# Remainders of the shared units moved from GpSimd to VectorE, rank sums in bf16, and the inverse of the places one matmul group earlier

### What is the reference?

```python
h = edge_filter(x)                                 # (8, 256, 256): 2048 tokens of 256 channels
h = layernorm(h + long_convolution(h))
xf = h.reshape(-1, 256)                            # here begins what the change touches
logits = relu(xf @ Wr1 + br1) @ Wr2 + br2          # 8 experts
gates = softmax(logits)
tg, ti = top_k(gates, 2)
tg = softmax(tg / 2)
out = silu(xf @ Ws1 + bs1) @ Ws2 + bs2             # the shared expert, for all tokens, I = 1024
for e in range(8):
    y = silu(xf @ We1[e] + be1[e]) @ We2[e] + be2[e]
    out = out + sum(tg * (ti == e)) * y
return layernorm(h + out)
```

### What does the change do?

GpSimd's `lo` goes; VectorE makes `h1_lo` of the first five units, in pieces placed between its routing steps. GpSimd only makes a bf16 copy of the two constant matrices of the rank sums, and moves rows. `both` is kept in bf16, and so are the rank sums' matmuls; the matmul that counts tokens per expert stays in float32. The inverse's 32 matmuls stand ahead of `g1(3)` instead of behind it. On VectorE `give(0)` and the sources stand ahead of the table of the slots' experts, and `w1l(1)`, `give(2)` and `xl(5)` stand ahead of `h1l(4)`.

```diff
@@ -677,8 +677,7 @@
     hrow, xT, small, eps_t, bank = (keep[k] for k in ("hrow", "xT", "small", "eps", "bank"))
     acc = hrow
     br2, b1_in, b2_rows = (keep[k] for k in ("br2", "b1_in", "b2_rows"))
-    RAMP, BEFORE, ONES = small[:, 4 * P:5 * P], small[:, EARLY:EARLY + P], small[:, EARLY + P:EARLY + 2 * P]
-    IDENT = small[:, 3 * P:4 * P]
+    RAMP, IDENT = small[:, 4 * P:5 * P], small[:, 3 * P:4 * P]
     END = EARLY + 2 * P + E * E
     UPTO = small[:, END - E * E:END].rearrange("p (e f) -> p e f", f=E)
     OWN = small[:, END:END + 1]
@@ -745,9 +744,11 @@
             return sb(name, list(shape), dt)
         logit, eq, key, rank = rt("logit"), rt("eq"), rt("key"), rt("rank")
         pick = rt("pick", (P, 2, TILES, E))
-        mine = rt("mine", (P, 2, TILES, E))
+        mine = odd[:, 26 * P:28 * P].rearrange("p (k t e) -> p k t e", k=2, e=E)
         best = [rt("best0", (P, TILES)), rt("best1", (P, TILES))]
-        both = rt("both")
+        both = rt("both", dt=BF16)
+        order_b = odd[:, 28 * P:29 * P].bitcast(BF16)
+        BEFORE, ONES = order_b[:, 0:P], order_b[:, P:2 * P]
         col, col2 = rt("col", (P, TILES)), rt("col2", (P, TILES))
         gate_w = rt("gate_w", (P, 2, TILES))
         rev = rt("rev", (P, E))
@@ -772,7 +773,7 @@
         s_b1t, s_b1c = sem("s_b1t"), sem("s_b1c")
         s_soft = sem("s_soft")
         s_ro = sem("s_ro")
-        s_picked = sem("s_picked")
+        s_order, s_picked = sem("s_order"), sem("s_picked")
         s_rank = sem("s_rank")
         s_pos = sem("s_pos")
         s_in_tile, s_in_row, s_inverse = sem("s_in_tile"), sem("s_in_row"), sem("s_inverse")
@@ -854,13 +855,6 @@
 
         @block.gpsimd
         def _(pool):
-            def lo(u):
-                par = u % 2
-                for q in range(2):
-                    pool.wait_ge(s_hhi[q], rounded(u))
-                    pool.tensor_tensor(h1_lo[:, par, 4 * q:4 * q + 4, :], h1[:, 4 * q:4 * q + 4, :],
-                                       h1_hi[:, par, 4 * q:4 * q + 4, :].bitcast(F32), ALU.subtract).then_inc(s_hlo[q], 1)
-
             def hi(u):
                 par = u % 2
                 pool.wait_ge(s_g2, u - 1)
@@ -886,13 +880,11 @@
                     pool.indirect_dma_start(ys_d, bass.IndirectOffsetOnAxis(ap=places[:, tile:tile + 1].bitcast(U32), axis=0),
                                             y[:, u % 2, j, :], None).then_inc(s_sent[u % 2], 16)
 
-            for u in range(FIRST - 1):
-                lo(u)
+            pool.tensor_copy(order_b, small[:, EARLY:EARLY + 2 * P]).then_inc(s_order, 1)
             pool.wait_ge(keep["s_rows_d"], 16 * PAIRS)
             pool.wait_ge(s_source, 1)
             gather(FIRST)
             gather(FIRST + 1)
-            lo(FIRST - 1)
             for u in range(FIRST, LAST):
                 if u + 2 < LAST:
                     gather(u + 2)
@@ -1085,15 +1077,15 @@
             pe.transpose(XB[:, 0:(E + 1) * IC], b1_in[:], IDENT[0:(E + 1) * IC, 0:(E + 1) * IC]).then_inc(s_b1t, 1)
             g1(0)
 
+            pe.wait_ge(s_order, 1)
             pe.wait_ge(s_picked, 1)
             pe.matmul(RB[:, 128:256], BEFORE, both[:].rearrange("p t e -> p (t e)"), start=True, stop=False)
             for t in range(TILES - 1):
                 n = TILES - 1 - t
                 pe.matmul(RB[:, 128 + (t + 1) * E:256], ONES, both[:, t:t + 1, :].broadcast_to([P, n, E]),
                           start=False, stop=(t == TILES - 2))
-            pe.matmul(RB[:, 256:256 + E], ONES, n_exp[:], start=True, stop=True).then_inc(s_rank, 1)
+            pe.matmul(RB[:, 256:256 + E], small[:, EARLY + P:EARLY + 2 * P], n_exp[:], start=True, stop=True).then_inc(s_rank, 1)
             for u in range(1, FIRST):
-                g1(u)
                 if u == 3:
                     for i in range(K_TOP * TILES):
                         if i % (K_TOP * TILES // 2) == 0:
@@ -1103,6 +1095,7 @@
                                        in_tile[:, i].rearrange("p v a -> p (v a)"),
                                        start=(i == 0), stop=(i == K_TOP * TILES - 1))
                     mm.then_inc(s_inverse, 1)
+                g1(u)
                 g2(u - 1)
             transposes(FIRST)
             g2(FIRST - 1, (0,))
@@ -1235,7 +1228,7 @@
             step(dve.tensor_tensor(col2[:], best[0][:], best[1][:], ALU.subtract))
             assert done[0] == GAP
             w2l(0)
-            xl(2)
+            h1l(0, 0)
 
             full, odd = blocks[:, 0, :], blocks[:, 1, :]
             full_end, odd_end = ends[:, 0, :], ends[:, 1, :]
@@ -1261,6 +1254,8 @@
             issue(dve.tensor_scalar(spill_from[:], base[:], -float(T), float(T * FULL), ALU.mult, ALU.add))
             issue(dve.tensor_scalar(base_rows[:], base[:], float(T), None, ALU.mult))
             step(dve.scalar_tensor_tensor(odd_by[:], full_end, -2.0, odd_by[:], ALU.mult, ALU.add))
+            h1l(0, 1)
+            xl(2)
             issue(dve.tensor_tensor(eq[:], RB[:, 128:256].rearrange("p (t e) -> p t e", e=E), tiles_of(spill_from[:]), ALU.is_ge))
             issue(dve.tensor_tensor(key[:], RB[:, 128:256].rearrange("p (t e) -> p t e", e=E), tiles_of(odd_from[:]), ALU.is_ge))
             step(dve.tensor_tensor(odd_by[:], odd_by[:], spill[:], ALU.subtract))
@@ -1269,8 +1264,8 @@
             issue(dve.scalar_tensor_tensor(rank[:], eq[:], odd_rows[:, 0:1], rank[:], ALU.mult, ALU.add))
             step(dve.tensor_tensor(key[:], key[:], tiles_of(odd_by[:]), ALU.mult))
             step(dve.tensor_tensor(rank[:], rank[:], key[:], ALU.add))
-            step(dve.tensor_tensor(mine[:], pick[:], rank[:].unsqueeze(1).broadcast_to([P, 2, TILES, E]), ALU.mult))
-            step(dve.tensor_reduce(pos_f[:], mine[:], X, ALU.add))
+            step(dve.tensor_tensor(mine, pick[:], rank[:].unsqueeze(1).broadcast_to([P, 2, TILES, E]), ALU.mult))
+            step(dve.tensor_reduce(pos_f[:], mine, X, ALU.add))
             step(dve.tensor_copy(pos[:], pos_f[:]))
 
             places_of = pos[:].rearrange("p k t -> p (k t)")
@@ -1279,6 +1274,8 @@
             issue(dve.tensor_copy(to_tile[:], pos_tile[:]))
             step(dve.tensor_copy(to_row[:], pos_row[:]))
             n = K_TOP * TILES
+            h1l(1, 0)
+            h1l(1, 1)
             for part in range(2):
                 if part:
                     xl(3)
@@ -1292,6 +1289,21 @@
                 dve.tensor_tensor(in_row[:, i, :], to_row[:, i].unsqueeze(2).broadcast_to([P, n // 2, P]),
                                   RAMP.unsqueeze(1).broadcast_to([P, n // 2, P]), ALU.is_equal).then_inc(s_in_row, 1)
 
+            h1l(2, 0)
+            h1l(2, 1)
+            dve.wait_ge(keep["s_rows_d"], 16 * PAIRS)
+            give(0)
+
+            dve.wait_ge(s_inverse, 1)
+            held_row, held_tile = (RB[:, INVERSE + i * SLOT_TILES:INVERSE + (i + 1) * SLOT_TILES] for i in range(2))
+            issue(dve.tensor_scalar(place_f[:], held_tile, 1.0, float(DUMP - P), ALU.is_ge, ALU.mult))
+            step(dve.tensor_scalar(wrap_f[:], held_tile, float(P), None, ALU.mult))
+            step(dve.tensor_tensor(wrap_f[:], wrap_f[:], held_row, ALU.add))
+            issue(dve.tensor_tensor(place_f[:], place_f[:], wrap_f[:], ALU.add))
+            step(dve.tensor_scalar(source_f[:], wrap_f[:], -float(P), 0.0, ALU.add, ALU.max))
+            issue(dve.tensor_scalar(wrap_f[:], source_f[:], float(TOKENS), -float(TOKENS), ALU.is_ge, ALU.mult))
+            step(dve.tensor_tensor(places[:], place_f[:], EMPTY, ALU.max))
+            dve.tensor_tensor(sources[:], source_f[:], wrap_f[:], ALU.add).then_inc(s_source, 1)
             step(dve.tensor_tensor(cmp[:, 0:FULL, :], full_end.unsqueeze(1).broadcast_to([P, FULL, E]),
                                    RAMP[:, 0:FULL].unsqueeze(2).broadcast_to([P, FULL, E]), ALU.is_le))
             issue(dve.tensor_reduce(slot_f[:, 0:FULL], cmp[:, 0:FULL, :], X, ALU.add))
@@ -1309,30 +1321,20 @@
             step(dve.tensor_scalar(slot_f[:], slot_f[:], float(E - 1), None, ALU.min))
             dve.tensor_copy(slot_e[:], slot_f[:]).then_inc(s_pos, 1)
 
-
+            xl(4)
+            give(1)
+            h1l(3, 0)
+            h1l(3, 1)
             dve.wait_ge(s_soft, 2)
             for k in range(2):
                 step(dve.tensor_scalar(gate_w[:, k, :], col2[:], 0.5 - k, 0.5, ALU.mult, ALU.add))
-            dve.wait_ge(keep["s_rows_d"], 16 * PAIRS)
-            give(0)
-            xl(4)
-
-            dve.wait_ge(s_inverse, 1)
-            held_row, held_tile = (RB[:, INVERSE + i * SLOT_TILES:INVERSE + (i + 1) * SLOT_TILES] for i in range(2))
-            issue(dve.tensor_scalar(place_f[:], held_tile, 1.0, float(DUMP - P), ALU.is_ge, ALU.mult))
-            step(dve.tensor_scalar(wrap_f[:], held_tile, float(P), None, ALU.mult))
-            step(dve.tensor_tensor(wrap_f[:], wrap_f[:], held_row, ALU.add))
-            issue(dve.tensor_tensor(place_f[:], place_f[:], wrap_f[:], ALU.add))
```

(9 more changed lines are left out.)

### What does the profiler show before the change?

How to read it: one execution, slowest core, us unless ns; L and a number is a source line. 1 busy time by engine, 2 the same in 40 slices (tenths; PEclk the granted TensorE clock), 3 DMA queues, 4 the chain that set the end, 5 groups by cost and what they waited for, 6 DMA issues and landing times.

```text
span 499.6 us, 9059 instructions
## 1 busy us (share of the span) xinstructions
PE 446.4 (89%) x3430; PEld 405.4 (81%) x3430; DVE 365.6 (73%) x475; ACT 313.7 (63%) x574; POOL 260.4 (52%) x171
## 2 busy tenths in 40 slices
PE   0789979988699979999999999999999999999970
PEld 0676646434599979999999999999999999999970
DVE  5815897541689963678976878887886998685895
ACT  6574224333775507868886886878676787688532
POOL 3012778860064555428866785869676787351000
PEclk9999999987699989999999999999999999999995
DMA  8415711111000064666877685777587677501904
GB/s 283 131 22 143 274 55 42 37 49 42 1 1 1 1 247 142 239 217 220 284 223 293 205 280 191 247 295 258 195 265 276 212 251 264 190 33 46 313 1 168
DMA packets 28033, 82.89 MB, mean 166 GB/s; under 512 B 3461, under 2 KB 18382, under 8 KB 21206
## 3 DMA queue, kind: packets, MB, share of 16 engines
q1 hardware_dynamic: 23008, 70.08, 42.0%
q0 software_dynamic: 3744, 10.23, 5.3%
q10 hardware_dynamic: 1238, 2.01, 1.1%
HBM read 72.59 MB, written 9.31 MB: 164 GB/s over the span
## 4 chain that ended last, share of the span: by engine, by line
PE 59%; DVE 6%; issue 5%; DMA 1%; ACT 1%; POOL 0%; SPq 0%; DVEq 0%; POOLq 0%
PE psum L1067 27%; PE psum L1052 24%; PE psum L1045 4%; PE psum L1047 2%; DVE hrow L1359 2%; PE psum L1081 2%; DVE stats L1343 1%; DMA raw<-ys_d 1%; DVE h_lo L1165 1%; DMA ys_d<-y,places 1%; PE psum L1092 1%; ACT hrow L1015 0%; POOL ys_d L886 0%; DVE scratch L1159 0%; DVE mv L1347 0%
## 5 line engine op out<-in xcount | busy, mean ns | idle before, releaser
L1067 PE MATMUL psum<-w_hi,h_hi 128*128 128x256 f32 x440 | 127.3, 289 | 4.5 <-issue 4.5
L1052 PE MATMUL psum<-x_split,w_hi 128*128 128x256 f32 x736 | 120.6, 287 | 5.4 <-DVE w_lo L1216 3.0
L1067 PE MATMUL psum<-w_lo,h_hi 128*128 128x256 f32 x440 | 125.0, 284 | 0.0
L1067 PE MATMUL psum<-w_hi,h_lo 128*128 128x256 f32 x440 | 125.0, 284 | 0.0
L1052 PEld LDWEIGHTS psum<-x_split,w_hi 128*128 128x128 f32 x736 | 103.0, 195 | 6.7 <-issue 3.4
L1067 PEld LDWEIGHTS psum<-w_hi,h_hi 128*128 128x128 f32 x440 | 85.0, 193 | 4.6 <-issue 4.6
L1067 PEld LDWEIGHTS psum<-w_lo,h_hi 128*128 128x128 f32 x440 | 85.1, 194 | 0.0
L1067 PEld LDWEIGHTS psum<-w_hi,h_lo 128*128 128x128 f32 x440 | 85.0, 193 | 0.0
L886 POOL DMA_INDIRECT ys_d<-y,places x39 | 70.8, 1816 | 16.0 <-issue 8.1
L1052 PE MATMUL psum<-x_split,w_lo 128*128 128x256 f32 x368 | 74.9, 285 | 0.0
L1165 DVE TENSOR_TENSOR h_lo<-scratch,h_hi 128x1024 fp32r<-128x1024 f32 (+1 forms) x54 | 56.3, 1042 | 24.2 <-POOL h_hi L873 20.9
(11 more groups left out here) (198 smaller groups left out, 802.0 us busy)
## 6 DMA issues: line engine op xcount, KB each, us to landing
raw<-in_W_dram SPq DMA_DIRECT2D x26, 1024.0 KB, 5.1
odd<-in_W_dram SPq DMA_DIRECT2D x26, 1024.0 KB, 5.1
image<-in_x_dram SPq DMA_DIRECT2D x8, 768.0 KB, 5.8
rows_d<-hrow SPq DMA_DIRECT2D x4, 512.0 KB, 2.9
raw<-ys_d SPq DMA_DIRECT2D x8, 256.0 KB, 4.9
odd<-ys_d SPq DMA_DIRECT2D x8, 256.0 KB, 6.5
b_rows<-in_b_dram ACTq DMA_DIRECT2D x1, 1152.0 KB
out_dram<-hrow SPq DMA_DIRECT2D x1, 1024.0 KB, 4.4
```

The source lines that it names most:

```text
L1052: mm = pe.matmul(to, w[:, wpar, c, i], x_split[:, par, part, c, :], start=(n == 0 and c == 0), stop=(n == 2 and c == 1))
L1067: mm = pe.matmul(RB[:, 0:M] if last and j else G2[par][:, j * M:(j + 1) * M], h[:, par, ic, j * P:(j + 1) * P], w[:, wpar, ic, :], start=( ...
```

### How fast was the old version?

| what | value |
|---|---|
| time, median of 3 runs | 499.88 us (499.35 to 501.81) |
| the profiled execution's own time, its span | 501.36 us, 499.6 us |
| busy of the span: PE, DVE, ACT, POOL | 89%, 73%, 63%, 52% |
| chain that ended last: PE | 59%, of it L1067 27% and L1052 24% |
| `h_lo` of four 128x256 parts (128x1024), mean of one: POOL L861, DVE L1165 | 2824 ns (x10), 1042 ns (x54) |
| `w_hi` of 128x2048 (L917 ACT), mean of one | 1916 ns |
| `x_split` remainder of 128x512 (L1151 DVE, at 178.38) | 0.68 us |

### What was expected?

TensorE was taken to bound this stretch. Gains of 5.8 us (gap and slow clock) and 2.6 (rank sums), together 8.4, less 4.7 for the new wait and its clock, net 3.7 us: 496.2 us, range 493.5 to 499.2.

### What happened to the run time?

New time over old: 0.9918, so faster.

The changed kernel takes 496.31 us (median of 6 runs, 495.67 to 497.45) against 500.30 us (6 runs, 499.35 to 501.81): a ratio of 0.9918, 95% interval 0.9901 to 0.9934. The profiled execution took 496.37 us, its span is 494.5 us.

A forecast was written before the change was run, and what follows sets the result against it.

The forecast's parts named there:

- two gains: On TensorE's path: the gap ahead of g2(2) with its slow clock, 5.8 us, and cheaper rank sums, 2.6; together 8.4 us.
- new wait: TensorE ahead of g2(4): stands about 3.7 us for h1l(4), behind xl(5), xh(5) and transposes(5); 4.7 us with the clock.
- The gap: TensorE between the inverse and g2(2): 4.52 us idle plus about 1.3 us of slow clock would go, 5.8 us.
- case against: VectorE, with ten h_lo more, late to the inverse and g2(0), clock dropping: near 502 us; no chance of its own.
- The rank sums: On TensorE's path: 3.4 us in float32, about 0.8 in bf16 at the inverse's rate, so 2.6 us gained.
- The low clock behind it: TensorE after the wait ahead of g2(4): may run at the low clock, costing about 1 us.
- the prediction's reason: Without GpSimd's h_lo VectorE's slot table is no longer slowed, so give(0) ends well before g2(2); gap worth 5.8 us.
- Eight stalls of some 2 us: On VectorE beside GpSimd's h_lo: some eight stalls of about 2 us go, against ten added pieces of 1.04 us.
- the inverse's inputs: On VectorE: ready near 163 us, about 2 us before TensorE comes to them.

### Why was the prediction right?

The prediction was 496.2 us, a sum of two gains and one new wait; the kernel takes 496.31. The two gains and the wait are there. That the time agrees to 0.1 us is luck: from the first rank sum to the last slots the change gives 2.8 us where the sum had 3.7, another 1.2 us comes from outside these stretches, and the kernel before took 500.30 us in the runs beside the changed one, where the sum started from 499.88.

**The main cause.** The kernel is faster because TensorE no longer stands for 4.52 us between the inverse's matmuls and g2(2), the second product of the third unit, and no longer runs at a low clock behind that gap. The stretch that holds it, from g1(1) to the transposes of unit 5, fell from 53.40 to 47.98 us. The gap was put at 5.8 us with its clock; it was 5.4 net of a wait of 0.34 us that appeared ahead of g2(0), the first unit's second product, because VectorE was late with the remainder. The prediction had that lateness in its case against, and not in its sum.

**The rank sums.** They were put at 2.6 us, from the rate of the inverse's bf16 matmuls, and gave 2.9: from the first of them to g1(1) it was 3.71 us and is 0.80. With them in float32 again the kernel took 499.93 us. Most of the gain lasted because there was little behind the sums to swallow it: some 0.6 us of it went into the wait ahead of g2(0), which the kernel with the float32 sums does not have.

**The new wait.** TensorE was to stand some 3.7 us ahead of the first half of g2(4), since the remainder of unit 4 now came behind a chain that begins with TensorE's own transposes. It stood 3.83 us. The low clock behind it was put at 1 us and was the term most off, at 1.7: from the transposes to g1(5) the kernel took 8.48 us instead of 3.31, so beyond the 3.83 about 1.3 us there, and g1(5) itself took 0.4 us more than without it (6.13 us to the next transposes against 5.76). With the remainder of unit 4 put back ahead of the three VectorE steps w1l(1), give(2) and xl(5), the wait was 0.18 us and the time 491.66, 4.7 us less. So this one order takes back some 5 us of the 8.3 that the change wins.

**Where the reasoning was off.** The prediction saw rightly that g2(2) waited for VectorE's give(0), and then let the gap go because GpSimd's h_lo (the remainders that VectorE now makes) goes: give(0) stands behind the slot table, and the table is slow beside GpSimd. The runs show that the move of h_lo was not needed for that. In the kernel before, putting give(0) ahead of the table, with GpSimd still making h_lo, closed the gap whole and gave 495.62 us, as much as the entire change. Conversely, with give(0) alone put back behind the table, the changed kernel keeps the gap closed, as the prediction's reason would have it: the table is then done at 169.3 us instead of 177.5, g1(3) stands between the inverse and g2(2), and from g1(1) to the transposes of unit 5 it is 47.96 us beside 47.98. The change closes the gap twice over.

**What the move of h_lo does.** It makes the rest of the change bearable. The stalls are real: subtractions on GpSimd that nobody waits for made a VectorE step on nine elements a partition take 2.30 us instead of 0.17, beside a GpSimd operation of 2.40 us, and cost the changed kernel 11.5 us. With GpSimd making h_lo of units 0 to 3 again, the inverse, now ahead of g1(3), waited 4.7 us for its inputs and the kernel took 505.27 us. Eight stalls of some 2 us were forecast to go, and the eight VectorE operations of 1.66 to 3.04 us in the trace of before are back at 0.16 to 0.80 in that of after; in exchange VectorE makes ten remainders of about 1.2 us, and the inverse's inputs were ready at 161.4 us, where 163 had been forecast, 2.0 us before TensorE came to them.

The Trainium skill, "SBUF — State Buffer", section "Who interferes with whom", says that a VectorE instruction with two SBUF inputs contends with a GpSimd instruction that reads SBUF, and that the one that starts later is blocked until the other ends. The traces agree: the step on nine elements began 0.13 us after GpSimd's operation and ended with it (186.12 beside 186.09 us), though it takes 0.17 us alone. By the same rule GpSimd is the one that waits when it starts second. The trace of before has that as well, two h_lo that took 7.31 us together, where two by themselves take 4.9, the first of them begun 0.08 us behind a VectorE subtraction of 2.29 us. GpSimd's timeline there, then two rows of VectorE's:

```profile
139.82 7.31 POOL L861 TENSOR_TENSOR h_lo<-scratch,h_hi 128x1024 fp32r<-128x1024 f32 x2 [31.80 <-ACT h_hi L946]
```

```profile
139.74 2.29 DVE L1141 TENSOR_TENSOR w_lo<-raw,w_hi 128x2048 fp32r<-128x2048 f32 x1
...
144.76 2.40 DVE L1243 TENSOR_SCALAR limit<-small 128x8 f32<-128x8 f32 x1
```

Two inputs in SBUF are not needed for a stall: the last row, one of the eight, reads one (0.17 us in the changed kernel). Steps with an input in PSUM went on: L1264 and L1265 of the kernel before, begun at 151.61 and 151.82 us, took 0.29 and 0.28 us while GpSimd's h_lo ran from 151.43 to 153.88.

**What stays open.** From the first rank sum to the last slots TensorE's work is 2.8 us shorter, while the medians differ by 4.0 us. The other 1.2 lie ahead of the first rank sum or behind the slots, where the code is nearly the same and single profiles differ by as much. The earlier place of the inverse was not tried by itself, so its own share is not shown. Nor is it shown whether the place of give(0) is worth something in the changed kernel: with it alone put back the time was 498.00 us, 1.7 above the changed kernel, and 1.1 of that lay, in the profile, at the low clock ahead of g1(5).

### What carries over to other kernels?

Before giving work to another engine to speed up a chain, ask whether the operation that the bottleneck waits for has to stand at the end of that chain: here one moved step was worth as much as the whole rewrite. When an engine takes over work, look at each place where it now stands ahead of or behind what the bottleneck needs next; one late remainder cost some 5 us, and moving it ahead of three other steps gave them back. Elementwise work on GpSimd is not free just because GpSimd has time for it: here VectorE steps of 0.17 us, working from SBUF at that moment, waited until it was over, up to 2.4 us.

### What was not expected of the hardware?

The same wait had different prices. The changed kernel and four of its variants stood 3.83 us ahead of g2(4), with the same TensorE instructions around it; from the transposes to g1(5) they took 8.48, 8.88, 9.56, 9.68 and 9.70 us. What differs is when the clock fell. In the changed kernel the matmuls behind the wait still started 0.12 us apart for 1.5 us, then 0.21 us apart, and the first half of g2(4), 24 matmuls, took 4.05 us. With the float32 rank sums the clock had fallen before the wait was over, and the same 24 took 5.26 us; the granted clock from 195 to 200 us was 0.51 there, near the lower level of 1.2 GHz. In the kernel before with give(0) alone moved ahead of the slot table, where TensorE stood only 0.55 and 0.56 us at this place, the granted clock stayed at 1.00, the full 2.4 GHz. So a wait of this length cost its own time and then 1.3 to 2.6 us more up to g1(5) (8.48 or 9.70, less 3.83 and the 3.31 that the kernel before took without the wait). What set the moment at which the clock fell is not shown.
